# Masked weights merged on VectorE, and the last product in fp32 column tiles

### What does this kernel compute?

```python
x = x + L0(x)     # dense 1024x1024, and a low-rank part chosen per batch
x = x + L1(x)     # 64x64 over the tokens, chosen per batch
x = x + L2(x)     # dense, top-2 gated low-rank experts
x = x + L3(x)
# L3(h):
output = einsum('bsi,oi->bso', h, W) + b
sign = (2 * mask - 1).astype(h.dtype)
diff = einsum('bsi,bio->bso', h, sign)
return output + diff * coeff[:, None, None]
```

### What was edited?

The sign, the coefficient and Q are now put together before the product: for each batch w = coeff x sign + Q, 128 x 512 in float32, for every step. GpSimd makes the even sign tiles and ScalarE the odd ones, in the place of the mask; VectorE merges each batch of a tile (two operations of 128 x 512 a step, all 16 steps). TensorE then multiplies 64 columns of `x3t` (one batch's tokens) by that batch's w: two float32 matmuls a step, of 128 x 64 by 512 columns, with outputs in partitions 0 to 63 and 64 to 127 of one bank. The splits of x3 and of Q into high and low parts fall away, as do the adds of `finish_adds`; all copies of x3 into `x3t` in the iterations are ScalarE's. The ring has 16 tiles, one for each step, and a mask tile of the next pair is fetched into its place when its step is done.

```diff
-    RING = 8
-    AHEAD = 4
...
+            def to_sign(q, s):
+
+                pool.wait_ge(mask_ok[s], 16 * (q + 1)).then_inc(mask_seen, 1)
+                nc.gpsimd.tensor_scalar(slot(s, False), slot(s), 2.0, -1.0, ALU.mult, ALU.add).then_inc(sign_even, 1)
+
+            def signs(q, more):
+                for s in range(4, STEPS, 2):
+                    to_sign(q, s)
+                if more:
+                    to_sign(q + 1, 0)
+                    to_sign(q + 1, 2)
...
+            def merge(q, s):
+
+                if s % 2 == 0:
+                    dve.wait_ge(sign_even, KT * q + s // 2 + 1)
+                else:
+                    dve.wait_ge(sign_odd, KT * q + s // 2 + 1)
+                h, k = s // KT, s % KT
...
+                for b in range(2):
+                    ins = nc.vector.scalar_tensor_tensor(
+                        out=slot(s, False)[:, b, :], in0=slot(s, False)[:, b, :],
+                        scalar=coeff_sb[:, bass.ds(2 * q + b, 1)],
+                        in1=q_raw[:, k, HALF * h:HALF * h + HALF], op0=ALU.mult, op1=ALU.add)
+                ins.then_inc(w_dve, 1)
...
+            def finish(q, h):
 
                 dve.wait_ge(slice_used, STEPS * q + KT * (h + 1))
...
+                dve.wait_ge(stored, 16 * (2 * q + h + 1))
+                nc.vector.tensor_tensor(out_sb[:, :], back_ps[h][:, :], bias_sb[:, HALF * h:HALF * h + HALF], ALU.add)\
+                    .then_inc(out_ok, 1)
...
-                for n, (a, b) in enumerate(((1, q_hi), (1, q_lo), (4, q_hi))):
-                    ins = mm(ps, x3t_of(k, end, slice(a, a + 2)), b[:, k, cols],
-                             start=(k == 0 and n == 0), stop=(k == KT - 1 and n == 2))
+            def product(ps, s, cols):
+
+                k = s % KT
+                for b in range(2):
+                    ins = mm(ps[TOK * b:TOK * b + TOK, cols], x3t[:, k, b, :], slot(s, False)[:, b, cols],
+                             start=(k == 0), stop=(k == KT - 1))
                 return ins
 
-            def sign_step(k, banks, signs, end=False):
-
-                for b, ps in enumerate(banks[1:]):
-                    ins = mm(ps[:, :], x3t_of(k, end, slice(2 * b, 2 * b + 2)), signs[:, b, :],
-                             start=(k == 0), stop=(k == KT - 1))
-                ins.then_inc(slice_used, 1)
...
+            def back_group(q, n):
+
+                h, last = n // 2, isinstance(q, int) and q == PAIRS - 1
+                if n == 0:
+                    pe.wait_ge(moved_act, 2 * q + 1)
+                if n == 1:
+                    pe.wait_ge(moved_act, 2 * q + 2)
+                if n % 2 == 0:
+                    pe.wait_ge(out_ok, 2 * q + h + 1)
...
+                for s in range(4 * n, 4 * n + 4):
+                    weights_ready(q, s)
+                    product(back_ps[h], s, slice(0, HALF)).then_inc(slice_used, 1)
...
+            front = [("back", 0)] + [("v", k) for k in range(KT)] + [("x3", 0, k) for k in range(3)] + [("low",)]
+            front += [("x3", 0, 3), ("x3", 0, 4), ("x3", 0, 5), ("lora",), ("x3", 0, 6), ("x3", 0, 7), ("x3", 1, 0)]
+            front += [("back", 1), ("x3", 1, 1), ("gated",), ("x3", 1, 2), ("x3", 1, 3), ("tail", 0), ("back", 2)]
+            front += [("x3", 1, 4), ("x3", 1, 5), ("x3", 1, 6), ("x3", 1, 7), ("tail", 1), ("back", 3)]
```

More of the change, by code:

```diff
@@ L114, in layers_kernel @@
     x_in, o = at("x_in", [P, D], F32)
-    last_out = [at(f"last_out{h}", [P, HALF], F32, o + 4 * HALF * h)[0] for h in range(2)]
+    last_out, _ = at("last_out", [P, HALF], F32, o)
     yt, o_yt = at("yt", [P, KT, 2, P], F32R)
     bw_raw, _ = at("bw_raw", [P, KT, RL], F32, o_yt)
[L118 to L121, removed]
+    out_sb, _ = at("out_sb", [P, HALF], F32)
+    a_raw, _ = at("a_raw", [P, 2, KT, RL], F32)
     bias_sb, _ = at("bias_sb", [P, D], F32)
-    sign, o_ring = at("sign", [P, RING, 2, HALF], F32R)
-    mask_in, _ = at("mask_in", [P, RING, 2, HALF], I32, o_ring)
+    w_left, o_ring = at("w_left", [P, KT, 2, HALF], F32)
+    mask_left, _ = at("mask_left", [P, KT, 2, HALF], I32, o_ring)
     m0_hi, m0_lo, m0_raw = [], [], []
@@ L163, in layers_kernel @@
         c_ps = [bank("c0"), bank("c1")]
[L164 to L169, removed]
+        back_ps = [bank("d0"), bank("d1")]
+        last_ps = [back_ps[1], c_ps[1]]
+        set_ps = [[c_ps[0], c_ps[1], back_ps[0]], [r0, r1, r2]]
         ident_ok = sem("ident_ok")
@@ L204, in layers_kernel @@
         moved_act, moved_dve = sem("moved_act"), sem("moved_dve")
[L205 to L212, removed]
+        mask_ok = [sem(f"mask_ok{s}") for s in range(STEPS)]
+        mask_seen = sem("mask_seen")
+        sign_even, sign_odd = sem("sign_even"), sem("sign_odd")
+        w_dve, slice_used = sem("w_dve"), sem("slice_used")
+        bias_in, out_ok, stored = sem("bias_in"), sem("out_ok"), sem("stored")
         x_v = x.rearrange("(n b) c f -> n (b c) f", b=2)
@@ L229, in y_cols, with quadrant, slot @@
             return slice(TOK * b, TOK * b + TOK)
[L231 to L242, removed]
+        def quadrant(h, i, j):
             src = x3b[BLK * i:BLK * i + BLK, :].rearrange("p (k j c) -> p k j c", k=KT // 2, j=4)[:, :, j, :]
             at_c = BLK * (i % 2)
-            return half_of(h, end, True)[BLK * j:BLK * j + BLK, :, 3 * (i // 2), at_c:at_c + BLK], src
+            return x3t[BLK * j:BLK * j + BLK, 4 * h:4 * h + 4, i // 2, at_c:at_c + BLK], src
+        def slot(s, whole=True):
+            left, right = (mask_left, mask_right) if whole else (w_left, w_right)
+            return left[:, s, :, :] if s < KT else right[:, s - KT, :, :]
         def in8(ps):
@@ L337, in _ @@
             load_a(labelers_of(1))
-            for s in range(4, RING):
+            for s in range(4, STEPS):
                 load_mask(0, s)
@@ L342, in iteration @@
                 q = t - 1
-                for s in range(STEPS):
[L344 to L355, removed]
+                if prefetch:
+                    sp.wait_ge(y_done, 2 * t + 2)
+                    load_g(t + 1)
+                    load_x(t + 1)
+                    sp.wait_ge(a_lo_ok, t + 1)
+                    load_a(labelers_of(t + 1))
+                for s in range(STEPS):
                     sp.wait_ge(slice_used, STEPS * q + s + 1)
-                    load_mask(q if s < STEPS - RING else q + 1, (s + RING) % STEPS)
+                    load_mask(q + 1, s)
                     if s == 9:
-                        sp.wait_ge(out_ok, 2 * q + 2)
+                        sp.wait_ge(out_ok, 2 * q + 3)
                         store(q, 0)
-                if prefetch:
-                    sp.wait_ge(out_ok, 2 * q + 3)
-                    store(q, 1)
+                sp.wait_ge(out_ok, 2 * q + 4)
+                store(q, 1)
             with sp.Fori(1, PAIRS - 1) as t:
@@ L367, in _ @@
             iteration(PAIRS - 1, False)
[L368 to L373, removed]
+            q = PAIRS - 1
+            sp.wait_ge(out_ok, 2 * q + 3)
+            store(q, 0)
             quarter = HALF // 2
             for c in range(2):
-                sp.wait_ge(out_ok, 2 * PAIRS + 1 + c)
+                sp.wait_ge(out_ok, 2 * q + 4 + c)
                 cols = slice(quarter * c, quarter * c + quarter)
-                sp.dma_start(out_v[PAIRS - 1, 1][:, cols], last_out[1][:, cols]).then_inc(stored, 16)
-            sp.wait_ge(stored, 16 * (2 * PAIRS + 1))
+                sp.dma_start(out_v[q, 1][:, cols], last_out[:, cols]).then_inc(stored, 16)
+            sp.wait_ge(stored, 16 * (2 * PAIRS + 2))
         @block.gpsimd
@@ L405, in _ @@
                 pool_diag(q_raw[:, k, P * k:P * k + P]).then_inc(q_diag, 1)
+            with pool.Fori(0, PAIRS - 1) as q:
+                signs(q, True)
+            signs(PAIRS - 1, False)
         @block.scalar
@@ L437, in _, with a_hi @@
                     hi(m0_hi[k - 1][:, FIRST:, :], m0_raw[k - 1][:, FIRST:, :]).then_inc(m0_hi_ok, 1)
-            def a_hi(t, tile=a_raw):
+            def a_hi(t):
                 act.wait_ge(a_in, 32 * (t + 1))
@@ L442, in a_hi @@
                     act.wait_ge(v_done, t)
-                hi(pair_a(pv_hi), tile[:, :, :, :]).then_inc(a_hi_ok, 1)
-            a_hi(0, a_first)
+                hi(pair_a(pv_hi), a_raw[:, :, :, :]).then_inc(a_hi_ok, 1)
+            a_hi(0)
             act.wait_ge(b2_in, 16)
@@ L471, in y_hi @@
                 hi(yt[:, :, 0, y_cols(b)], in8(ps)).then_inc(y_hi_ok, 1)
-            def q_upper(k):
-                act.wait_ge(q_diag, k + 1)
-                hi(q_hi[:, k, :], q_raw[:, k, :]).then_inc(q_hi_ok, 1)
             def to_sign(q, s):
[L479 to L484, removed]
+                act.wait_ge(mask_ok[s], 16 * (q + 1))
+                nc.scalar.activation(slot(s, False), slot(s), ACT.Copy, scale=2.0, bias=-1.0).then_inc(sign_odd, 1)
+            to_sign(0, 1)
+            to_sign(0, 3)
             y_hi(0, 0, r2)
             y_hi(0, 1, r1)
-            for k in q_first:
```

(267 more changed lines are left out.)

155 lines of the change are left out of this document (25 added, 130 removed), and 4 rows, old and new, of the table fill.

### What does the profiler show before the change?

How to read it: one execution, slowest core, us unless ns; L and a number is a source line. 1 busy time by engine, 2 the same in 40 slices (tenths; PEclk the granted TensorE clock), 3 DMA queues, 4 the chain that set the end, 5 groups by cost and what they waited for, 6 DMA issues and landing times.

```text
span 695.5 us, 13228 instructions
## 1 busy us (share of the span) xinstructions
PE 685.0 (98%) x4342; PEld 593.2 (85%) x4342; DVE 455.2 (65%) x1072; ACT 306.7 (44%) x574; POOL 15.1 (2%) x25
## 2 busy tenths in 40 slices
PE   8999999999999999999999999999999999999997
PEld 7999999788888888888888888888888888888876
DVE  5721225776767776768686768686768676777657
ACT  5411214544445454535353535353636363545353
POOL 4100001000000000000000000000000000000000
PEclk9999999999999999999999999999999999999999
DMA  8410155677878787878787878787878787778893
GB/s 333 129 48 30 61 152 193 219 247 264 263 268 280 266 283 249 286 263 282 256 294 247 296 239 304 242 307 227 311 248 298 258 289 265 278 267 288 278 359 123
DMA packets 89520, 170.26 MB, mean 245 GB/s; under 512 B 9762, under 2 KB 14754, under 8 KB 89506
## 3 DMA queue, kind: packets, MB, share of 16 engines
q1 hardware_dynamic: 89218, 169.68, 71.9%
q10 hardware_dynamic: 288, 0.40, 0.3%
HBM read 161.66 MB, written 8.39 MB: 244 GB/s over the span
## 4 chain that ended last, share of the span: by engine, by line
PE 92%; DMA 3%; DVE 2%; ACT 1%; SPq 1%; issue 1%; DVEq 0%; POOL 0%; ACTq 0%; POOLq 0%
PE d_base L974 24%; PE c L947 22%; PE d_m L981 15%; PE r L867 7%; PE r L924 6%; PE c L867 5%; PE c L963 3%; PE d_base L867 3%; PE r L911 2%; DMA mask_in<-in_mask 1%; PE c L961 1%; PE c L974 1%; DMA a_raw<-in_labelers 1%; DMA m_raw<-in_w 1%; PE r L981 1%
## 5 line engine op out<-in xcount | busy, mean ns | idle before, releaser
L947 PE MATMUL c<-pv_hi,yt 128*128 128x448 f32 (+1 forms) x512 | 183.7, 387 | 0.0
L974 PE MATMUL d_base<-q_hi,x3t 128*128 128x512 f32 (+1 forms) x488 | 176.4, 393 | 0.1
L480 ACT ACTIVATE sign<-mask_in 128x1024 fp32r<-128x1024 int32 x124 | 129.1, 1054 | 72.4 <-DMA mask_in<-in_mask 71.9
L981 PE MATMUL d_m<-sign,x3t 128*128 128x512 f32 x480 | 141.9, 392 | 0.0
L499 ACT ACTIVATE x_raw<-x3b 32x128 f32<-32x128 f32 x248 | 76.1, 307 | 87.8 <-DVE x3b L672 45.4
L947 PEld LDWEIGHTS c<-pv_hi,yt 128*128 128x128 f32 x512 | 96.3, 188 | 19.2
L974 PEld LDWEIGHTS d_base<-q_hi,x3t 128*128 128x128 f32 x488 | 91.4, 188 | 19.3 <-issue 0.2
L981 PEld LDWEIGHTS d_m<-sign,x3t 128*128 128x128 f32 x480 | 90.0, 188 | 18.5 <-DVE out_sb L754 0.4
L643 DVE TENSOR_SCALAR sign<-mask_in 128x1024 fp32r<-128x1024 int32 x124 | 84.2, 691 | 28.7 <-DMA mask_in<-in_mask 26.7
L947 PE MATMUL c<-pv_lo,yt 128*128 128x512 f32 (+1 forms) x256 | 97.4, 380 | 0.0
L974 PE MATMUL d_base<-q_lo,x3t 128*128 128x512 f32 (+1 forms) x244 | 95.7, 392 | 0.0
(11 more groups left out here) (143 smaller groups left out, 790.7 us busy)
## 6 DMA issues: line engine op xcount, KB each, us to landing
mask_in<-in_mask SPq DMA_DIRECT2D x248, 512.0 KB, 5.8
x_in<-in_x SPq DMA_DIRECT2D x16, 512.0 KB, 4.3
out_x<-out_sb SPq DMA_DIRECT2D x30, 256.0 KB, 4.1
q_raw<-in_w3t SPq DMA_DIRECT2D x8, 512.0 KB, 5.4
last_mask<-in_mask SPq DMA_DIRECT2D x8, 512.0 KB, 8.4
m_raw<-in_m2ext SPq DMA_DIRECT2D x7, 580.0 KB, 9.0
a_raw<-in_labelers SPq DMA_DIRECT2D x30, 128.0 KB, 2.7
m_raw<-in_w SPq DMA_DIRECT2D x6, 512.0 KB, 3.4
```

The costliest lines, as they stand in the source:

```text
L480: nc.scalar.activation(sign[:, s % RING, :, :], mask_in[:, s % RING, :, :], ACT.Copy, scale=2.0, bias=-1.0).then_inc(sign_odd, 1)
L947: ins = mm(c_ps[h][:, 0:n_cols], yt[:, k, a, :], b[:, k, cols], start=(k == 0 and n == 0), stop=False)
L974: ins = mm(ps, x3t_of(k, end, slice(a, a + 2)), b[:, k, cols], start=(k == 0 and n == 0), stop=(k == KT - 1 and n == 2))
L981: ins = mm(ps[:, :], x3t_of(k, end, slice(2 * b, 2 * b + 2)), signs[:, b, :], start=(k == 0), stop=(k == KT - 1))
```

### How long did it take before?

| | before |
|---|---|
| median of 3 runs | 698.42 us |
| profiled execution, its own time | 697.38 us |
| its span in the trace | 695.5 us |
| TensorE matmuls busy | 685.0 us (98%) |
| VectorE busy | 455.2 us (65%) |
| ScalarE busy | 306.7 us (44%) |
| GpSimd busy | 15.1 us (2%) |
| TensorE in the chain that ended last | 92% of the span |
| HBM | 161.66 MB read, 8.39 MB written, 244 GB/s |
| VectorE busy from 155 to 645 us (the pipelined iterations) | 350.41 us |
| granted TensorE clock from 155 to 645 us | 1.00 |

### Faster or slower?

The kernel now needs 2.0% more time.

The changed kernel takes 712.26 us (median of 4 runs, 711.05 to 713.64) against 698.12 us before on the same chip. The ratio is 1.0205, 95% interval 1.0179 to 1.0232: slower by 14 us, about 2%.

A forecast was written before the change was run, and what follows sets the result against it. VectorE replaces TensorE as the limit: 29.7 us of work, about 31.5 with waits, plus 6 to 8 from GpSimd, about 37.5 an iteration, 2 more than before; over 15 iterations 30 us, so 728 us, range 660 to 785.

The forecast's parts named there:

- TensorE is relieved: TensorE's work in an iteration: falls by 4 to 9 us, to 26 to 32 us, from about 35.5.
- The low price of 0.6 us: Last product on TensorE: two column tiles of 512 columns cost 0.6 us if they run together, from 18 ns per small matmul.
- cautious bound: Last product on TensorE: two column tiles of 512 columns cost at most 0.9 us, against 1.15 for five fp32r matmuls.
- old period: Iteration of the kernel before: (636.6 - 315.78) / 9, given as about 35.5 us.
- VectorE's own work: VectorE in an iteration: 7.6 us stay, 32 merges add 22.1, making 29.7; about 31.5 with in-order waits.
- GpSimd's hold: Sign tiles of 1 to 1.5 us, eight an iteration, mostly meet merges and put 6 to 8 us on VectorE.
- sum of three terms: VectorE's iteration: 29.7 us of work, waits making about 31.5, and GpSimd's 6 to 8: about 37.5 us.
- The ends: First and last pair, outside the 15 iterations: claimed to change little.
- The strongest way to the other side: GpSimd's tiles slip into VectorE's other work or do not block merges: iterations of 32.5 us, kernel 655 us; faster 0.33.

### Why was the prediction right in direction and wrong in size?

The prediction was 728 us, slower by 30; the kernel measured 712.26 us, slower by 14 and inside the range of 660 to 785. The direction and the mechanism held, and one term was too large: what GpSimd takes from VectorE.

**Main cause.** The change makes the last product cheaper on TensorE and hands the merging of 16 weight tiles an iteration to VectorE, which becomes the limit: busy 34.0 us of each iteration's 36.4, where an iteration took 35.6 us before. Of the 34.0 us, 4.7 are GpSimd's sign tiles holding VectorE's merges up. With GpSimd's sign tiles left out and all 32 merges kept, the kernel took 665.1 us against 698.18 before, and VectorE 29.3 us an iteration. (That kernel merges the even tiles straight from the mask, so it computes with coeff x mask there and not with coeff x sign; the merges are as many and as wide.) Without the hold the change would gain 33 us; GpSimd's tiles cost 47.

**TensorE is relieved: right, by less than said.** The prediction took 4 to 9 us an iteration off TensorE, to 26 to 32 us. With the merges cut to 8 columns and TensorE's work untouched, the iteration took 32.1 us, so 3.5 us came off. The low price of 0.6 us for a step of the last product was a misreading. The 64 records of the block of small matmuls are 32 matmuls in the code: a float32 matmul leaves two records. Read so, 64 columns of a quarter of the array take 36 ns and not 18, and the same scaling gives 1.16 us a step, no relief at all. A step took 0.9 us; this is the prediction's cautious bound, but no sum stood behind that bound, so that it came out is luck. None of it entered the time, since VectorE was taken as the limit. (The prediction's old period, (636.6 - 315.78) / 9, is 35.6 us and not 35.5; 35.64 was measured.)

**VectorE's own work: right.** Predicted were 29.7 us of work and 1.8 us of in-order waits an iteration. Measured were 29.3 us without GpSimd's tiles, and 2.4 us idle in the changed kernel. 1.8 us of that idle time are one wait. ScalarE makes sign tile 9 only after a transpose that itself waits for VectorE. With the two calls swapped, the kernel took 692.08 us, below the kernel before (ratio 0.988, 0.9837 to 0.9922). So this wait alone is worth more than the whole loss of 14 us, as GpSimd's 4.7 us are: with either of the two taken away alone, the time falls below that of the kernel before.

**GpSimd's hold: the step that failed.** The prediction gave a sign tile 1 to 1.5 us, let eight an iteration "mostly" meet merges, and put 6 to 8 us on VectorE; its 37.5 us take the low end, 6. The eight tiles cost VectorE 4.7 us, 0.59 each. The price of a meeting was about right, and the meetings were too many. In the changed kernel's timelines, eight merges with two tiles beside them, then a tile beside operations that read PSUM:

```profile
312.81 6.94 DVE L611 SCALAR_TENSOR_TENSOR w_left<-w_left,coeff_sb,q_raw 128x512 f32<-128x512 f32 x8
314.22 1.56 POOL L358 TENSOR_SCALAR w_right<-mask_right 128x1024 f32<-128x1024 int32 x1 [2.53 <-DMA mask_right<-in_mask]
317.73 1.49 POOL L358 TENSOR_SCALAR w_right<-mask_right 128x1024 f32<-128x1024 int32 x1 [1.94 <-DMA mask_right<-in_mask]
...
246.86 1.05 POOL L358 TENSOR_SCALAR w_right<-mask_right 128x1024 f32<-128x1024 int32 x1 [1.99 <-DMA mask_right<-in_mask]
247.35 0.65 DVE L705 TENSOR_TENSOR out_sb<-d,bias_sb 128x512 f32<-128x512 f32 x1
```

Eight merges alone take about 5.3 us (sixteen took 10.68 in the last pair), so each of the first two tiles cost 0.8 us; the third cost nothing. From 155 to 645 us, with each operation's time above its usual one counted, 61 of the 107 tiles lie beside merges alone and cost 0.79 us on average (0.78 to 0.88). The other 46 lie in part beside other operations and cost 0.38 on average, 11 of them nothing. Eight full meetings would have been 6.3 us, within the 6 to 8; the overlap was put too high. With every tile passed over twice the eight extra passes cost 5.2 us, 0.65 each.

The predicted iteration of 37.5 us, 2 over the old one, thus became 36.43, 0.8 over: GpSimd's hold was 1.3 us less than the 6 in the sum and VectorE's own work 0.4 less, and idle time was 0.6 more. A sum of three terms near 36 is compared with 35.6; an error of 1 us in one term is more than half of the forecast difference.

**The ends: missed.** "The first and last pair change little" was off: 4.9 of the profiled 16.3 us of difference come after the start of the last full iteration. Without them the result would lie still further below the forecast: the iterations alone lost 11.1 us, where the sum had 30. The last pair has 12 tiles to merge with TensorE waiting for them. In the changed kernel's timelines of VectorE and TensorE:

```profile
692.98 10.68 DVE L611 SCALAR_TENSOR_TENSOR w_right<-w_right,coeff_sb,q_raw 128x512 f32<-128x512 f32 x16
...
688.45 1.08 PE L901 MATMUL d<-w_left,x3t 128*64 128x512 f32 x4 [1.78 <-DVE w_left L611]
```

Sixteen merges take 10.68 us there, 1.33 us for the two of a step, against TensorE's 0.9.

**The strongest way to the other side** was named as GpSimd's tiles not blocking, with 32.5 us an iteration and 655 us. The run without those tiles had 33.2 us and 665.1 us, with TensorE as its limit (85% of the chain): the price of that way was about right, its condition did not come about.

### What carries over to other kernels?

When work moves from a full engine to one with room, write the sum of the receiving engine, including what a third engine takes from it: here 8 sign tiles of 1.05 us on GpSimd, an engine busy 24% of the span, cost VectorE 4.7 us an iteration and turned a gain of 33 us into a loss of 14. Count how many of those tiles will really meet operations that they hold up, not only what one meeting costs. To see it in a trace, look for the operations of VectorE that are stretched (max against median, by kind of input), not for waits of VectorE on GpSimd: in the iterations the trace lists none. And where an in-order engine waits on a round trip, put the work that others need ahead of it: one swap of two lines gave 20 us.

### What did the runs show of the hardware?

Two float32 matmuls of 128 x 64 by 512 columns, in two column halves, took 0.9 us a step: 16 records in 3.58 us, two for each of eight matmuls. At 2.4 GHz this is 2150 cycles for 512 columns, 4.2 a column for both together. The Trainium skill, "FP8 and Floating Point Precision", section "TensorE Precision Notes", gives true float32 four passes. By that, four passes of 512 columns at the 0.23 us that fp32r passes are apart in the kernel before are an estimated 0.92 us, and eight 1.84; the trace agrees with four, that is only if the two column halves ran at the same time.

A sign tile of GpSimd beside merges alone held VectorE up by 0.79 us on average, not for the 1.05 us that the tile takes by itself (61 tiles, 0.78 to 0.88).

A merge costs the same from an int32 tile as from a float32 tile (745 and 744 ns).

TensorE's clock was not expected to matter. With GpSimd's tiles passed over twice, its granted clock in the stretch from 155 to 600 us was 0.91. In that run's timeline the matmuls of 264 columns are at half pace after an idle time of 4.01 us, and at full pace from 325.84 us:

```profile
321.07 0.59 PE L851 MATMUL r<-pv_hi,yt 128*128 128x264 f32 x1 [4.01 <-DVE yt L520]
321.46 0.42 PE L851 MATMUL r<-pv_lo,yt 128*128 128x264 f32 x1
321.68 0.64 PE L851 MATMUL r<-pv_hi,yt 128*128 128x264 f32 x2
...
325.84 0.28 PE L851 MATMUL r<-pv_lo,yt 128*128 128x264 f32 x1
325.95 0.28 PE L851 MATMUL r<-pv_hi,yt 128*128 128x264 f32 x1
```

They start 0.22 us apart at first and 0.11 at the end: the two levels, 1.2 and 2.4 GHz. In this run TensorE thus worked more slowly after it had waited; what that cost was not measured by itself.
